# A second value piece among the transposes, a squaring on GpSimd and a new order at a group's end in a gated-slot-attention layer on eight cores

## The chip, the cores and the metric

The kernel runs as one launch on the 8 cores of one Trainium2 chip. Cores 2b and 2b+1 work on batch b and each writes the half of its tokens that it owns; the attention is computed on both. The metric is the device time of the slowest core in microseconds (us). It is 310.27 us before the change, the median of three runs (310.02, 310.27 and 311.79).

## What is computed

One decoder layer in fp32: attention, a mixture with four context experts and a feed-forward mixture, with a layer norm behind each. The change touches the attention alone. Cut to it, the reference is:

```python
B, T, HID = 4, 256, 256                  # of x
H, DK, DV, M, KW = 16, 128, 128, 128, 4
q, k = silu(conv4(h @ Wq, cq)), silu(conv4(h @ Wk, ck))   # conv4: causal, 4 taps per channel
v, w = silu(conv4(h @ Wv, cv)), l2norm(silu(conv4(h @ Ww, cv)))
g    = log_sigmoid(h @ Wf1 @ Wf2)
beta = sigmoid(h @ Wb)
def step(carry, xs):                     # a scan over the 256 tokens
    Sk, Sv = carry
    gt = exp(g_t);  bw = b_t[:, :, None] * w_t
    Sk = Sk * gt[:, :, None, :] + k_t[..., :, None] * bw[:, :, None, :]
    Sv = Sv * gt[..., None] + bw[..., None] * v_t[:, :, None, :]
    a  = softmax(einsum('bhd,bhdm->bhm', q_t, Sk) * SCALE)
    return (Sk, Sv), einsum('bhm,bhmd->bhd', a, Sv)
o = rmsnorm(o) * norm_w * sigmoid(h @ Wg1 @ Wg2 + bg2)
return o.reshape(...) @ Wo
```

## The kernel before

The 16 attention heads are worked in four **groups** of four (`G = 4`, `NS = 4`), counted h = 0 to 3. A tile holds 128 features or slots on the partitions and the 4 x 256 tokens of a group in 1024 columns, `T` = 256 columns a head. The scan is replaced by 8 **levels** that double the block length: the logits are a diagonal part (each token with itself) plus, per level, what the right half of a block sees of its left half.

Per group the engines run hand-written streams, in order, with semaphores between them:

- **Levels** (`a_level`, `t_level`, `s_level`): PE multiplies keys with queries (bank `MP`), transposes the decayed write weights (bank `TP`) and multiplies both (bank `SP_`). VectorE (DVE) masks the first (`mask`) and scales the last (`scale`), ScalarE (ACT) copies, and GpSimd (POOL) updates the decays (`update`) and adds the level's logits to `s_t` (`add`).
- **Softmax**: the logits are transposed, ACT takes exponentials tile by tile into `a_n` (L1084), and PE transposes each of the eight tiles back as soon as its exponential is done (L749). ACT and DVE copy the two banks into `a_t`.
- **Weights and outputs**: eight products with the scaled probabilities (L760, L787, L791; POOL and DVE scale them, L1535 and L1262), selected into `ws_t` by DVE (L1310), copied into `wd_t` and `wx_t` by ACT, and multiplied with the values (L808, L811).
- **End of a group**: `w_norms(h + 1)` sums the squares of the next group's write keys, ACT takes logarithm and exponential of them (L949, L954), DVE forms the write weights `bw_t` (L1201), PE sums the diagonal logits (`diagonal`, bank `SP_`), DVE multiplies them into `s_t` (`first_logits`, L1207), the outputs are normed (L1343) and transposed into `SP_` (L829), and DVE gates them into `og_t` (L1355). The product with Wo of a group is made one group later (`wo_product(h - 1)`, bank `J[1]`), and DVE adds it (`wo_add`, L1223).

Beside it the next group's projections are made. A **piece** is half of a kind (write keys, keys, queries, values, two gates): 4 products of 128x256, numbered 2 x kind + half, in bank `J[0]` or `J[1]`; `ORDER` sets where each goes. ACT applies the last tap of the convolution (`act_tap`, L919), DVE the other three (`dve_taps`, six instructions, L1168), and only then is the bank free for the next but one piece (`cvt`). One piece follows each level; the second value piece, `2 * T_V + 1`, stands behind the third of the eight weight products:

```python
                mm.then_inc(w_d, 1)
                if k == 3:
                    piece(2 * T_V + 1)
```

The squares of the next group's write keys are taken by ACT (`act_square`, L943). POOL then multiplies the write keys with beta (`w_beta`, L1468). `bw_t` needs both. `keep_warm` is a matmul whose result nobody reads. PE waits for the first logits (`s0s`) before it transposes the normed outputs, since these go into the bank that the logits are read from.

## Time and profile before

| | before |
|---|---|
| median of three runs | 310.27 us |
| profiled execution | 310.1 us |
| span of its slowest core (core 5), all cores | 308.2 us, 303.9 to 308.2 us |
| granted TensorE clock of core 5, all cores | 0.972, 0.972 to 0.987 of full speed |
| busy in the span: PE / DVE / ACT / POOL | 281.5 / 215.7 / 200.5 / 140.3 us |
| the same as shares | 91 / 70 / 65 / 46% |

The span runs from the first instruction of the slowest core to its last; 1.9 us lie around it. Where a row names a releaser behind "<-", the engine stood idle before the instruction for so long, and that engine's work ended the wait. A matmul's row counts two records where the program has one fp32 matmul of 128x256 or 128x128, and one for a transpose; ends of PE rows are modelled and reach a little into the next row, so the distance from start to start is the better measure. Times of groups 1 and 2 can be set on each other: the diagonal sums start at 92.29, 152.93 and 212.12 us in groups 0, 1 and 2.

### The profile page before, as it was taken

To read this page: it belongs to the slowest core of one execution; us is meant where nothing else is said; L and a number is where in the kernel's file an instruction comes from. 1 tells how busy PE (TensorE), PEld (TensorE's weight loads), DVE (VectorE), ACT (ScalarE), POOL (GpSimd) and SP (SyncE) were. 2 spreads that over 40 slices of the span, in tenths; PEclk is the share of its full clock that TensorE was granted. 3 is DMA by queue.
4 is the path that set the end of the run, shared out by engine and by line. 5 is a ranking of instruction groups with operands and counts; after the bars stand their busy time and mean duration, and the time that the engine had idled before them with its cause. 6 is when DMAs were issued, how large, how long until landed. Compare 5 with 4: busy or idle time off the path is not lost. (4 is left out here: it accounts for less than half of the span.)

```text
span 308.2 us, 6383 instructions; the slowest of 8 cores (303.9 to 308.2 us)
## 1 busy us (share of the span) xinstructions
PE 281.5 (91%) x2440; PEld 243.6 (79%) x2440; DVE 215.7 (70%) x456; ACT 200.5 (65%) x355; POOL 140.3 (46%) x120
## 2 busy tenths in 40 slices
PE   5999799999996999999999999999899698999594
PEld 5677598997974899979788998887688597878492
DVE  1486698986788699766998996769854655635562
ACT  1388989659597686695978848959775526223160
POOL 0004099732917785338188841662999270000000
PEclk9799999999999799999999999999999799999869
DMA  6958751231220122212012000002930000000000
GB/s 164 329 112 268 188 131 62 68 100 38 73 68 1 30 53 68 94 36 70 2 68 72 0 1 0 4 2 82 303 140 0 2 4 0 2 0 1 0 3 17
DMA packets 6255, 20.47 MB, mean 66 GB/s; under 512 B 832, under 2 KB 1360, under 8 KB 5968
## 3 DMA queue, kind: packets, MB, share of 16 engines
q1 hardware_dynamic: 6224, 20.05, 21.8%
q8 instruction: 20, 0.33, 0.4%
q14 instruction: 11, 0.09, 0.1%
HBM read 19.90 MB, written 0.15 MB: 65 GB/s over the span
## 5 line engine op out<-in xcount | busy, mean ns | idle before, releaser
L1168 DVE SCALAR_TENSOR_TENSOR pre<-j,taps_t,pre 128x255 f32<-128x255 f32 (+2 forms) x192 | 77.5, 473 | 16.2 <-ACT pre L919 16.2
L551 PE MATMUL j<-x_t,wts 128*128 128x256 f32 x256 | 62.1, 387 | 4.2 <-DVE pre L1168 2.1
L551 PEld LDWEIGHTS j<-x_t,wts 128*128 128x128 f32 x256 | 47.3, 192 | 14.1 <-issue 8.5
L1516 POOL TENSOR_TENSOR s_t<-s_t,tm_t 128x512 f32<-128x512 f32 x28 | 36.0, 1285 | 25.7 <-DVE tm_t L1254 25.5
L919 ACT ACTIVATE pre<-j,taps_t 128x256 f32<-128x256 f32 x64 | 26.7, 471 | 12.6 <-PE j L551 12.6
L1535 POOL TENSOR_TENSOR ap_t<-a_t,lev 128x512 f32<-128x512 f32 x16 | 21.1, 1338 | 26.2 <-ACT a_t L1087 26.2
L715 PE MATMUL s<-am_t,rt_t 128*128 128x128 f32 x224 | 29.7, 276 | 0.7 <-issue 0.4
L1254 DVE TENSOR_TENSOR tm_t<-s,lev 128x512 f32<-128x512 f32 x28 | 19.3, 690 | 13.6 <-PE s L715 13.6
L715 PEld LDWEIGHTS s<-am_t,rt_t 128*128 128x128 f32 x224 | 27.4, 192 | 1.4 <-DVE am_t L1237 1.1
L1047 ACT ACTIVATE rt_t<-t 128x512 f32<-128x512 f32 x28 | 16.4, 587 | 15.7 <-PE t L695 15.7
L679 PEld LDWEIGHTS m<-pre,ap_t 128*128 128x128 f32 x192 | 25.3, 196 | 1.3 <-ACT ap_t L970 0.2
L679 PE MATMUL m<-pre,ap_t 128*128 128x128 f32 x192 | 26.2, 280 | 0.0
L1548 POOL TENSOR_TENSOR sm<-sm 128x2 f32<-128x2 f32 (+1 forms) x3 | 2.0, 654 | 51.4 <-DVE sm L1375 51.4
L1493 POOL TENSOR_TENSOR lev<-lev 128x512 f32<-128x512 f32 x20 | 24.6, 1232 | 0.0
L1485 POOL TENSOR_TENSOR lev<-lev 128x512 f32<-128x512 f32 x20 | 22.7, 1137 | 0.8 <-ACT lev L1019 0.8
L1019 ACT ACTIVATE lev<-lev 128x1024 f32<-128x1024 f32 x20 | 21.6, 1082 | 0.0
L1468 POOL TENSOR_TENSOR pre<-pre,beta_b 128x1024 f32<-128x1024 f32 x4 | 9.5, 2363 | 23.1 <-DMA beta_b<-beta_scratch 23.1
L970 ACT ACTIVATE ap_t<-pre 128x512 f32<-128x512 f32 x24 | 15.2, 634 | 5.4 <-PE m L679 5.3
L1055 ACT ACTIVATE a_t<-lev 128x512 f32<-128x512 f32 x24 | 15.3, 636 | 5.0 <-POOL lev L1493 3.9
L1493 POOL TENSOR_TENSOR lev<-bw_t,pre 128x512 f32<-128x512 f32 x4 | 6.1, 1524 | 27.0 <-DVE bw_t L1201 27.0
L1237 DVE TENSOR_TENSOR am_t<-m,cst 128x512 f32<-128x512 f32 x24 | 16.4, 684 | 2.2 <-PE m L679 1.8
L924 ACT ACTIVATE pre<-pre 128x1024 f32<-128x1024 f32 x16 | 16.6, 1056 | 0.1
(201 smaller groups left out, 584.3 us busy)
## 6 DMA issues: line engine op xcount, KB each, us to landing
wts<-in_w_proj SPq DMA_DIRECT2D x16, 512.0 KB, 4.8
wts<-in_w_mix SPq DMA_DIRECT2D x1, 2259.0 KB, 10.8
wts<-in_w_low SPq DMA_DIRECT2D x8, 256.0 KB, 3.1
beta_b<-beta_scratch SPq DMA_DIRECT2D x4, 512.0 KB, 6.1
wo_t<-in_w_o SPq DMA_DIRECT2D x4, 512.0 KB, 7.0
pre<-in_w_ctx SPq DMA_DIRECT2D x1, 1024.0 KB, 7.3
cst<-in_consts SPq DMA_DIRECT2D x1, 608.0 KB, 10.3
lev<-in_w_setup SPq DMA_DIRECT2D x1, 272.0 KB, 6.3
```

What stands on the lines that cost most here:

```text
L551: mm = nc.tensor.matmul(out, wts[:, o:o + P], x_t[:, c * T:(c + 1) * T], start=(c == 0), stop=(c == DC - 1))
L679: mm = nc.tensor.matmul(out[:, b * P:(b + 1) * P], left_stationary(keys, kl_t, b, l), right_of_batch(queries, b, l), start=True, stop=True)
L715: mm = nc.tensor.matmul(out[:, b * P:(b + 1) * P], buf(rt_t, l)[:, b * P:(b + 1) * P], buf(am_t, l)[:, b * P:(b + 1) * P], start=True, sto ...
L919: nc.scalar.activation(pt(par, which)[:, s * T:(s + 1) * T], J[i % 2][:, j * T:(j + 1) * T], ACT.Copy, scale=tap_col(h, s, which, TAPS - 1 ...
L924: nc.scalar.activation(pt(par, which), pt(par, which), ACT.Silu).then_inc(vsl if which == T_V else sil, 1)
L1019: nc.scalar.activation(kept_pair(l, u), kept_pair(l - 1, u), ACT.Copy).then_inc(kpt, 1)
L1168: nc.vector.scalar_tensor_tensor(y[:, n:T], J[i % 2][:, j * T:(j + 1) * T - n], tap_col(h, s, which, TAPS - 1 - n), y[:, n:T], ALU.mult, A ...
L1254: nc.vector.tensor_tensor(compact(buf(tm_t, l), l), compact(SP_[l % 2][:, :], l), decay, ALU.mult).then_inc(sms, 1)
L1485: nc.gpsimd.tensor_tensor(halves(p_of(par, l), u)[:, :, 1, :], hp[:, :, 1, :], hp[:, :, 0, u - 1:u].to_broadcast([P, N // (2 * u), u]), AL ...
L1493: nc.gpsimd.tensor_tensor(halves(q_of(par, l), u)[:, :, 0, :], halves(qv, u)[:, :, 0, :], hp[:, :, 1, u - 1:u].to_broadcast([P, N // (2 * ...
L1516: nc.gpsimd.tensor_tensor(dst, dst, src, ALU.add).then_inc(sas, 1)
L1535: nc.gpsimd.tensor_tensor(compact(ap_t[:, k % APS * HALF:(k % APS + 1) * HALF], l), right(a_t[:, :], l), p_right(par, l), ALU.mult).then_i ...
```

## The change

It moves work and takes a little out:

- PE makes the second value piece of the next group one product at a time, behind the transposes 0, 2, 5 and 7 of the probabilities (`pe_value_step`, `VALUE_STEPS`; each product of two fp32 matmuls summed over `DC` is two steps). The two `keep_warm` there stay in the last group alone. With it, ACT's tap of that piece goes ahead of `act_values`, and DVE's taps go between the two products of queries and keys.
- POOL squares the write keys behind its last scaled probabilities and ahead of `w_beta`; ACT's squaring goes. ACT's activation of the queries goes ahead of `act_values`.
- At a group's end PE makes the product with Wo ahead of the diagonal sums, and the transposes of the normed outputs go into the banks `TP` (in all but the last group), so the wait for the first logits there goes. DVE norms the outputs ahead of the first logits and adds the Wo product behind the gating. New waits: `t_level` 2 and 3 for the gated outputs, `s_level` 1 and 2 for the first logits, the second piece of a later group for `wo_add`.
- At the end of group 0, which has no Wo product, PE makes the first two pieces of group 2 around the diagonal sums; the second of them leaves the first level of group 1.

```diff
+VALUE_STEPS = (0, 2, 5, 7)
...
+    turn_bank = lambda h, half: SP_[half] if h == G - 1 else TP[1 - half]
...
+            if i == 1 and h > 2:
+                pe.wait_ge(wo_a, h - 2)
...
+    def pe_value_step(pe, h, n):
+        i, which = 2 * T_V + 1, T_V
+        if n == 0:
+            pe.wait_ge(d_w[which], 16 * (h + 1))
+            pe.wait_ge(sgd, 4 * h + i - 3)
+        j, c = n // DC, n % DC
+        o = which * KIND_COLS + (c * NS + HP + j) * P
+        mm = nc.tensor.matmul(J[1][:, j * T:(j + 1) * T], wts[:, o:o + P], x_t[:, c * T:(c + 1) * T],
+                              start=(c == 0), stop=(c == DC - 1))
+        if n == HP * DC - 1:
+            mm.then_inc(proj, 1)
...
+                elif h > 0:
+                    pe.wait_ge(ogs, 2 * h + l - 3)
...
-                if is_first(h):
-                    pe.wait_ge(s0s, 2)
-                else:
-                    pe.wait_ge(ogs, 2 * h - 1)
+                pe.wait_ge(s0s, 2 * h + 1)
...
+                else:
+                    pe.wait_ge(s0s, 2 * h + 2)
...
-                if l < LEVELS:
+                if l < LEVELS and not (h == 1 and l == 1):
                     piece(ORDER[l])
...
+                if i in VALUE_STEPS and not last:
+                    pe_value_step(pe, h + 1, VALUE_STEPS.index(i))
 
             pe.wait_ge(sms, 8 * h + 8)
-            keep_warm(2, out=WB[0])
+            if last:
+                keep_warm(2, out=WB[0])
...
-                if k == 3:
-                    piece(2 * T_V + 1)
...
+            if not is_first(h):
+                wo_pieces()
+            if is_first(h):
+                pe_piece(pe, h + 2, 0)
             if not last:
                 diagonal(h + 1)
-            if not is_first(h):
-                wo_pieces()
-            if ahead:
+            if is_first(h):
+                pe_piece(pe, h + 2, 1)
+            elif ahead:
                 pe_piece(pe, h + 2, 0)
-            if not last:
-                pe.wait_ge(s0s, 2 * h + 4)
...
-                act_square(act, h + 1, nxt)
             act_silu(act, h, par, T_V)
             if not last:
                 act_silu(act, h + 1, nxt, T_K)
+                act_silu(act, h + 1, nxt, T_Q)
+                act_tap(act, h + 1, nxt, 2 * T_V + 1, ORDER.index(2 * T_V + 1))
             act_values(act, h)
...
                 qk_product(h + 1, nxt)
+                dve_taps(dve, h + 1, nxt, 2 * T_V + 1)
                 qk1_product(h + 1, nxt)
-                dve_taps(dve, h + 1, nxt, 2 * T_V + 1)
...
             if not last:
+                w = pt(1 - par, T_W)
+                pool.wait_ge(sil, 3 * (h + 1) + 1)
+                pool.wait_ge(aps, pool_products(h, 8))
+                nc.gpsimd.tensor_tensor(w2_t[:, :], w, w, ALU.mult).then_inc(w2s, 1)
                 w_beta(h + 1, 1 - par)
```

On PE, in every group but the last, from the transposes of the probabilities (L749, after the change L767) over the weight products (L760, then L781) to the transposes of the values (L618, then L635); `j<-x_t,wts` is a piece or a step of one. Before:

```order
L749 MATMUL m<-cst,am_t 128x128 x8
L564 MATMUL s<-cst 128x128 x2
L760 MATMUL s<-a_t,bw_t 64x64 x16
L760 MATMUL s<-ap_t,lev 64x32 x16
L760 MATMUL t<-ap_t,lev 64x32 x32
L551 MATMUL j<-x_t,wts 128x256 x4
L760 MATMUL s<-ap_t,lev 64x32 x32
L618 MATMUL m<-cst,pre 128x128 x8
```

After the change, on the same engine at the same place:

```order
L767 MATMUL m<-cst,am_t 128x128
L570 MATMUL j<-x_t,wts 128x256
L767 MATMUL m<-cst,am_t 128x128 x2
L570 MATMUL j<-x_t,wts 128x256
L767 MATMUL m<-cst,am_t 128x128 x3
L570 MATMUL j<-x_t,wts 128x256
L767 MATMUL m<-cst,am_t 128x128 x2
L570 MATMUL j<-x_t,wts 128x256
L781 MATMUL s<-a_t,bw_t 64x64 x16
L781 MATMUL s<-ap_t,lev 64x32 x16
L781 MATMUL t<-ap_t,lev 64x32 x32
L781 MATMUL s<-ap_t,lev 64x32 x32
```

The four products of the piece have moved from between the weight products into the transposes, and the two `keep_warm` (`s<-cst`) are gone.

On PE at the end of group 0, from the diagonal sums (`s<-tm_t,ones_f`) over the transposes of the normed outputs (L829, then L850) to the second level of group 1. Before:

```order
L591 MATMUL s<-tm_t,ones_f 128x512 x2
L551 MATMUL j<-x_t,wts 128x256 x4
L829 MATMUL s<-cst,am_t 128x128 x8
L679 MATMUL m<-pre,ap_t 128x128 x4
L695 MATMUL t<-cst,a_t 128x128 x4
L591 MATMUL s<-qk_t,ones_f 128x512
L551 MATMUL j<-x_t,wts 128x256 x4
L679 MATMUL m<-pre,ap_t 128x128 x4
```

After, at the same place:

```order
L555 MATMUL j<-x_t,wts 128x256 x4
L608 MATMUL s<-tm_t,ones_f 128x512 x2
L555 MATMUL j<-x_t,wts 128x256 x4
L850 MATMUL t<-cst,am_t 128x128 x8
L696 MATMUL m<-pre,ap_t 128x128 x4
L714 MATMUL t<-cst,a_t 128x128 x4
L608 MATMUL s<-qk_t,ones_f 128x512
L696 MATMUL m<-pre,ap_t 128x128 x4
```

One piece has moved ahead of the diagonal sums, the piece of the first level has moved ahead of the transposes, and these now go to a bank `t`.

On DVE at the end of groups 1 and 2, from the write weights (`bw_t`) to the gated outputs (`og_t`) and the Wo sum (`res_t`). Before:

```order
L1201 TENSOR_TENSOR bw_t<-pre,rt_t 128x1024
L1207 TENSOR_TENSOR s_t<-s,bw_t 128x512 x2
L1335 TENSOR_REDUCE sm<-a_t 128x4 x2
L1340 SCALAR_TENSOR_TENSOR sm<-sm 128x8
L1343 TENSOR_TENSOR am_t<-m,sm 128x512 x2
L1223 TENSOR_TENSOR res_t<-j,res_t 128x512
L1355 SCALAR_TENSOR_TENSOR og_t<-s,nw_t,pre 128x512 x2
```

After, at the same place:

```order
L1220 TENSOR_TENSOR bw_t<-pre,rt_t 128x1024
L1353 TENSOR_REDUCE sm<-a_t 128x4 x2
L1358 SCALAR_TENSOR_TENSOR sm<-sm 128x8
L1361 TENSOR_TENSOR am_t<-m,sm 128x512 x2
L1226 TENSOR_TENSOR s_t<-s,bw_t 128x512 x2
L1372 SCALAR_TENSOR_TENSOR og_t<-t,nw_t,pre 128x512 x2
L1242 TENSOR_TENSOR res_t<-j,res_t 128x512
```

The two products of the first logits have moved behind the norm, and the Wo sum behind the gating.

## Rows read from the trace of the kernel before

**Rows 1.** Windows: start:end, length, PE, PEld, DVE, ACT, POOL busy (x), PEclk, DMA
```profile
161.00:180.00 19.00, 19.00 (x132) 17.57 (x131) 17.14 (x38) 15.88 (x30) 15.45 (x15) 1.00 0.14 43
220.00:235.00 15.00, 13.73 (x111) 12.38 (x110) 8.66 (x13) 12.29 (x22) 14.55 (x14) 1.00 0.39 143
```

**Rows 2.** Timeline of PE, group 1: start, us, line, tile, [idle before]
```profile
133.33 2.05 PE L749 MATMUL m<-cst,am_t 128*128 128x128 f32 x8
...
136.16 1.15 PE L760 MATMUL s<-a_t,bw_t 128*64 128x64 f32 x32 [0.33 <-ACT a_t L1087]
...
140.01 1.99 PE L551 MATMUL j<-x_t,wts 128*128 128x256 f32 x8
141.94 2.06 PE L760 MATMUL s<-ap_t,lev 128*64 128x32 f32 x64
...
147.95 1.02 PE L591 MATMUL s<-rt_t,ones_f 128*128 128x512 f32 x2
...
152.93 1.96 PE L591 MATMUL s<-tm_t,ones_f 128*128 128x512 f32 x4 [0.42 <-ACT rt_t L949]
154.72 3.62 PE L644 MATMUL j<-wo_t,og_t 128*128 128x256 f32 x16
...
159.90 1.04 PE L829 MATMUL s<-cst,am_t 128*128 128x128 f32 x8
```

**Rows 3.** Timeline of PE, end of group 0 and start of group 1
```profile
94.08 1.89 PE L551 MATMUL j<-x_t,wts 128*128 128x256 f32 x8
98.94 1.16 PE L829 MATMUL s<-cst,am_t 128*128 128x128 f32 x8 [2.97 <-DVE am_t L1343]
...
109.47 1.05 PE L679 MATMUL m<-pre,ap_t 128*128 128x128 f32 x8
```

**Rows 4.** Windows, the stretch behind that wait (columns as in rows 1)
```profile
99.00:105.00 6.00, 6.00 (x28) 5.00 (x29) 3.50 (x7) 5.25 (x9) 3.80 (x4) 0.72 0.01 3
```

**Rows 5.** Timeline of PE, end of group 2
```profile
218.79 1.16 PE L829 MATMUL s<-cst,am_t 128*128 128x128 f32 x8 [1.25 <-DVE am_t L1343]
```

**Rows 6.** Timeline of ACT, group 1
```profile
132.82 2.18 ACT L1084 ACTIVATE am_t<-t,sm 128x128 f32<-128x128 f32 x8
...
149.37 0.84 ACT L919 ACTIVATE pre<-j,taps_t 128x256 f32<-128x256 f32 x2
...
152.68 1.15 ACT L954 ACTIVATE rt_t<-rt_t 128x512 f32<-128x512 f32 x2
```

**Rows 7.** Timeline of DVE, group 1
```profile
146.19 0.73 DVE L1310 COPY_PREDICATED ws_t<-msk,t 128x256 f32<-128x256 uint8 x1 [1.63 <-PE t L760]
147.12 1.23 DVE L1190 TENSOR_TENSOR tm_t<-pre 128x1024 f32<-128x1024 f32 x1 [0.20 <-ACT pre L924]
148.26 1.53 DVE L1193 TENSOR_TENSOR qk_t<-pre 128x512 f32<-128x512 f32 x1
150.24 2.43 DVE L1168 SCALAR_TENSOR_TENSOR pre<-j,taps_t,pre 128x255 f32<-128x255 f32 x6 [0.45 <-ACT pre L919]
...
153.93 1.23 DVE L1201 TENSOR_TENSOR bw_t<-pre,rt_t 128x1024 f32<-128x1024 f32 x1
...
157.76 0.46 DVE L1340 SCALAR_TENSOR_TENSOR sm<-sm 128x8 f32<-128x8 f32 x1
158.74 1.29 DVE L1343 TENSOR_TENSOR am_t<-m,sm 128x512 f32<-128x512 f32 x2 [0.52 <-ACT sm L1127]
```

**Rows 8.** Timeline of POOL, group 1
```profile
142.81 2.36 POOL L1468 TENSOR_TENSOR pre<-pre,beta_b 128x1024 f32<-128x1024 f32 x1
148.20 1.04 POOL L1485 TENSOR_TENSOR lev<-pre 128x512 f32<-128x512 f32 x1 [3.03 <-PE s L791]
...
156.71 1.49 POOL L1520 TENSOR_TENSOR bwg_t<-bw_t,pre 128x512 f32<-128x512 f32 x1
158.16 1.04 POOL L1485 TENSOR_TENSOR lev<-lev 128x512 f32<-128x512 f32 x1
```

**Rows 9.** Source view of L1193: duration in ns, shortest/median/longest, first and last start
```profile
L1193 DVE TENSOR_TENSOR qk_t<-pre x4: 683/1527/1528, 34.0 to 207.5; 128x512 f32<-128x512 f32 x4
```

More of the change, by code:

```diff
@@ L828, in body @@
                 for i in range(4 * half, 4 * half + 4):
-                    mm = nc.tensor.transpose(SP_[half][:, i % 4 * P:(i % 4 + 1) * P], a_n[:, i * P:(i + 1) * P], ident)
+                    mm = nc.tensor.transpose(turn_bank(h, half)[:, i % 4 * P:(i % 4 + 1) * P], a_n[:, i * P:(i + 1) * P],
+                                             ident)
                 mm.then_inc(ont, 1)
@@ L1095, in body @@
                 act_silu(act, h + 1, nxt, T_K)
+                act_silu(act, h + 1, nxt, T_Q)
+                act_tap(act, h + 1, nxt, 2 * T_V + 1, ORDER.index(2 * T_V + 1))
             act_values(act, h)
-            if not last:
-                act_silu(act, h + 1, nxt, T_Q)
             tiles = lambda x, w: x.rearrange("p (i t) -> p i t", t=w)
@@ L1109, in body @@
             nc.scalar.activation(wx_t[:, :], WB[8][:, :], ACT.Copy).then_inc(wxs, 1)
-            if not last:
-                act_tap(act, h + 1, nxt, 2 * T_V + 1, ORDER.index(2 * T_V + 1))
             nc.scalar.preload_act_table_set("natural_log_exp_and_others")
@@ L1205, in first_logits @@
             dve.wait_ge(bws, h + 1)
-            for half in range(2):
+            for half in HALF_ORDER:
                 nc.vector.tensor_tensor(s_t[:, half * HC:(half + 1) * HC], SP_[half][:, :],
@@ L1330, in body @@
                 bw_product(h + 1, nxt)
-                first_logits(h + 1)
             for half in range(2):
@@ L1346, in body @@
                                         ALU.mult).then_inc(ons, 1)
-            if not is_first(h) and not last:
-                wo_add(h - 1, J[1])
-            if not is_first(h):
+            if not last:
+                first_logits(h + 1)
+            if last:
                 dve.wait_ge(wo_d, h)
@@ L1355, in body @@
                 nc.vector.scalar_tensor_tensor(og_t[:, half * HC:(half + 1) * HC],
-                                               SP_[half][:, :], nw_t[:, 0:1],
+                                               turn_bank(h, half)[:, :], nw_t[:, 0:1],
                                                pt(par, T_S)[:, half * HC:(half + 1) * HC],
                                                ALU.mult, ALU.mult).then_inc(ogs, 1)
-            if last:
-                wo_add(h - 1, TP[1])
+            if not is_first(h):
+                wo_add(h - 1, TP[1] if last else J[1])
         heads(dve, body)
```

## The prediction, as it was put on record

> **What bounds the kernel now.** I read the windows by stage first, then the timelines of the four engines over a whole group, then the source view of one instruction. The windows [rows 1] show who sets the pace: in the levels of group 2 PE is busy for 19.00 of 19.00 us and DVE for 17.14, so PE sets it and DVE is close behind. In the levels of the last group, which has no projections beside it, it is POOL: 14.55 of 15.00 us, against 13.73 on PE. A microsecond won at the end of groups 0 and 1 therefore counts if PE reaches the next levels earlier, and at the end of group 2 if POOL does. POOL's chain there starts from the write weights (L1201), which L1493 reads.
>
> The reader should see four holes. In the transposes of the probabilities [rows 2] eight of them take 2.05 us, while eight without a wait take 1.04 us at L829: they follow ACT's exponentials, eight in 2.18 us [rows 6]. Behind them PE stands 0.33 us for ACT's copy. At the diagonal sums it stands 0.42 us for ACT's logarithm [rows 2]. At the transposes of the normed outputs it stands 2.97 us in group 0 [rows 3] and 1.25 us in group 2 [rows 5], both for DVE's norm. And behind the 2.97 us the granted clock is 0.72 over six microseconds [rows 4], a mix of the levels of 2.4 and 1.2 GHz, where the levels of group 2 have 1.00 [rows 1]. At full clock that work would be done 6.00 x 0.28 = 1.7 us sooner.
>
> All times below are on the clock of group 1; group 0 lies 154.72 - 94.08 = 60.64 us before it by the ends of the diagonal sums [rows 2, 3].
>
> **Value piece.** Between the weight products the piece costs 141.94 - 140.01 = 1.93 us of PE [rows 2], 1.72 us elsewhere (1.89 us busy at 94.08 less the overlap of some 0.17 us that a modelled end has [rows 3]). A step of it is a quarter, 0.43 to 0.48 us. One exponential comes each 0.27 us (2.18 / 8), a transpose takes about 0.11 us. Laid out from 133.33 (transpose, step, two transposes, step, three, step, two, step), the last transpose ends near 135.5 to 135.65 where it now ends near 135.25, so ACT's copy and the first weight product come 0.3 us late; the fourth step hides under the copy. The two `keep_warm` cost nothing now (PE waited behind them) and save nothing. PE gains 1.93 - 0.3 = 1.65 us and reaches the key sums at 147.95 - 1.65 = 146.3.
>
> **Squares on POOL.** POOL has not squared before; nearest is `w_beta`, the same 128x1024 tile in fp32, 2.36 us [rows 8]. Bounds: the 1.04 us of L1485 for half the elements, doubled, is 2.1 us; two such products of 1.49 us (L1520) are 3.0 us. I take 2.36. The five products ahead end 0.3 us later, at 143.1, the squares at 145.5, and PE asks at 146.3: 0.8 us of cover, 0.2 at the upper bound. Without cover each 0.1 us would be paid in three groups.
>
> **DVE and ACT up to the write weights.** The last selection on DVE waits 1.63 us for a PE product [rows 7], so it moves with PE and ends at 146.19 + 0.73 - 1.65 = 145.27. The query-key product (1.14 us from start to start) then meets POOL's squares. What that costs the trace shows: L1193 takes 0.683 us when POOL is idle and 1.53 us three times [rows 9]; in group 1 it starts at 148.26 while POOL runs L1485 from 148.20 to 149.24 [rows 7, 8], so it stood until POOL was done. Who goes first when POOL has the next instruction ready? The small L1340 starts at 157.76 under POOL's L1520, which ends at 158.20, and is done at 158.22, although the next POOL instruction follows at 158.16 and takes its usual 1.04 us [rows 7, 8]. So the waiting DVE instruction gets in between. I take that: products at 145.5 to 146.65, `w_beta` behind them to 149.0, taps (PSUM and one SBUF input, not held up in rows 7) 2.35 us to 149.0, the second product now 0.68 us to 149.7, then the 1.34 us that stand between the taps' end (152.59) and L1201: 151.05. ACT's exponentials end 6.91 us behind the selection [rows 6, 7], less the 0.85 us tap that moves away: 145.27 + 6.06 = 151.35. The write weights start at 151.35 instead of 153.93: 2.6 us sooner. The norm follows, without the first logits ahead of it (two instructions, about 1.25 us, like L1343's two): 158.74 - 2.6 - 1.25 = 154.9, its first half done at 155.55.
>
> The Trainium skill (SBUF — State Buffer, "Who interferes with whom") says that a VectorE instruction with two SBUF inputs contends with a GpSimd instruction that reads SBUF, and that whichever starts second waits for the whole of the first. It speaks against putting more work on POOL here, and the three long L1193 agree with it; rival A takes it to its end.
>
> **Group 1.** PE's Wo product fills the 0.42 us wait at the diagonal sums (ACT's logarithms end near 150.2, PE is through with the outputs at 150.85). PE gains 1.65 + 0.42 = 2.1 us: the transposes start at 157.8 and the norm is done. They need no wait for the first logits. The next level's transpose needs the first gated half; it is ready at 157.8 + 0.45 + 0.75, when PE is still in the level's first product. **2.1 us.**
>
> **Group 2.** No piece stands ahead of the transposes: Wo (3.46 us: 5.18 from 154.72 to 159.90 less a piece) and the sums (1.79) end at 156.1, the norm's first half at 155.55. The wait of 1.25 us is gone and PE is 3.5 us ahead. But the first logits (156.2 to 157.45) and the gating (to 158.15) come after it, PE then waits some 0.2 to 0.5 us for its bank, and POOL's chain, which binds the last group, starts with the write weights: **2.6 us.**
>
> **Group 0.** PE: key sums at 85.7, outputs through at 90.2, piece, sums, piece to 95.45; norm from 94.3, first half at 94.9. The transposes start at 95.45 without a wait instead of 98.94. Now DVE is late: norm to 95.5, logits to 96.75, gating 0.65 each (PE's next transpose waits 0.2 us, to 97.45), mask and scale of the first level to 99.55, taps to 101.9. The piece that follows the second level needs that bank; PE is there at 101.05 and waits about 1 us. Behind it (1.72 us) the product that now starts at 109.47 [rows 3] starts at 103.7: **5.8 us.** Check from the other side: 2.97 + 0.42 + 1.65 + 1.7 of clock = 6.7, less the new waits of 0.2 and 1.0, is 5.5. If the clock falls all the same, 1.7 us of it are lost.
>
> **Sum.** 5.8 + 2.1 + 2.6 = 10.5 us off the profiled execution's 310.1: 299.6. The median of the runs lies 0.17 us above that execution, so I forecast 299.8 us.
>
> **Rival A: POOL keeps the port.** `w_beta` starts straight behind the squares and DVE's product waits for both, until 147.85. The write weights come 2.05 us later than forecast; group 0 keeps 3.75 us, group 1 1.6 (the Wo product waits 0.5 us for the taps), group 2 0.5: 5.85 us, 304.4 us. For it: the 1.53 us of L1193. Against it: L1340 got in between two POOL instructions. POOL's next instruction starts before the last one has ended (158.16 against 158.20), which could give it the turn. The Trainium skill (SBUF — State Buffer, "Who interferes with whom") lets the issue order decide; by that rule too the turn would go to whichever the hardware counts as issued first, and L1340 is the one case here that shows it.
>
> **Rival B: the steps do not fit among the transposes.** If each step pays another 0.2 us behind a transpose, the first weight product comes 0.8 us later still in three groups: 302.2 us. For it: near the same place the piece took 1.93 instead of 1.72 us.
>
> **Rival C, slower: POOL's squares hold the key sums.** They stand ahead of everything at the group's end. To lose what is won, 10.5 / 3 = 3.5 us a group, the squares must end 4.3 us later than I put them, that is take 6.7 us instead of 2.36; at 7.8 us the kernel takes 313.4. For it: POOL's durations move with DVE (1.04 to 1.5 us for one size). Against it: no DVE instruction with two SBUF inputs stands between 143.1 and 145.3.
>
> **Numbers.** My forecast, 297.5 to 302, has 0.6; A 0.17; B 0.1; C 0.03; more gain than I see (the second query-key product and the norm sooner) 0.06; the change moving next to nothing, because another engine paces the levels, 0.04. The range 297 to 304.5 leaves out some of A, C and the last: it holds about 0.8. A measurement of this kernel can tell about 1% from no change. Faster by over 1% (under 307.2) are the forecast, A, B and the larger gain less a margin for what I missed: 0.9; within 1% 0.06; slower by over 1% 0.04.
>
> **What would show it.** In the profile after: no wait of PE at the transposes of the normed outputs, a granted clock of 1.00 at the start of group 1, a wait of about 1 us at its second piece; the piece's steps inside the transposes with the first weight product 0.3 us later; POOL's squares near 2.4 us and done before PE asks; the first query-key product under 1.5 us, the second 0.7 (A: the first near 3.5); the write weights 2.6 us sooner in each group. The forecast is wrong if PE waits at the key sums, if DVE's product waits through `w_beta`, or if the levels of group 1 run slower than before.

## Result and profile after

The changed kernel takes 300.78 us, the median of four runs (300.49 to 301.62), beside 310.14 us of the kernel before (309.88 to 311.79): a ratio of 0.969, 95% interval 0.966 to 0.973. A second set of six runs on another chip gave 299.90 us and 0.969 (0.964 to 0.974). The forecast was 299.8. Executions in which the cores of one die ran at a lower clock throughout are left out of all times here, and of the one such profile used, that of the kernel with both parts back, cores 0 to 5 are read, which this did not touch.

| | before | after |
|---|---|---|
| profiled execution | 310.1 us | 301.6 us |
| span of the slowest core, all cores | 308.2, 303.9 to 308.2 | 299.8 (core 0), 295.6 to 299.8 |
| PE / DVE / ACT / POOL busy | 281.5 / 215.7 / 200.5 / 140.3 | 276.5 / 214.6 / 198.5 / 148.8 |

The page of after, the first lines of its parts and the clock by slices:

```profile
span 299.8 us, 6363 instructions; the slowest of 8 cores (295.6 to 299.8 us)
PE 276.5 (92%) x2428; PEld 240.9 (80%) x2428; DVE 214.6 (72%) x456; ACT 198.5 (66%) x352; POOL 148.8 (50%) x123
PEclk9999999999999999999999999999999799999869
```

Below, the **time of a group** is from its first transpose of the probabilities to that of the next group; for group 2 it ends at the transposes of the last group's logits. In the kernel before these are 133.33 [rows 2] and its like one group on. Medians over the eight cores:

| | before | after | won | forecast |
|---|---|---|---|---|
| group 0 | 60.63 | 55.09 | 5.54 | 5.8 |
| group 1 | 59.19 | 57.61 | 1.58 | 2.1 |
| group 2 | 47.93 | 44.75 | 3.18 | 2.6 |
| sum | | | 10.30 | 10.5 |

The time fell by 9.36 us only. The first transpose of group 0, ahead of which the change does hardly anything, starts at 70.2 to 73.0 us on the cores of before and at 70.9 to 73.9 on those of after. On the slowest core of each the three groups won 9.6 us, and that start came 1.2 us later.

The windows of after, core 0: the end of group 0, and those that stand to the diagonal sums of their group as [rows 1]:

```profile
99.00:105.00 6.00, 5.01 (x32) 4.24 (x33) 5.58 (x12) 5.79 (x10) 6.00 (x6) 1.00 0.12 43
163.59:182.59 19.00, 18.87 (x140) 17.89 (x139) 16.90 (x38) 13.26 (x25) 11.44 (x12) 1.00 0.01 1
215.97:230.97 15.00, 13.06 (x107) 11.90 (x105) 8.04 (x12) 9.40 (x17) 14.48 (x14) 1.00 0.29 109
```

The clock of 0.72 [rows 4] is 1.00 now. PE still sets the pace in the levels of group 2 (18.87 of 19.00 us) and POOL in the last group (14.48 of 15.00).

PE's timeline in after, core 0, the ends of groups 0 and 1 and of group 2:

```profile
96.81 1.04 PE L850 MATMUL t<-cst,am_t 128*128 128x128 f32 x8
98.98 0.63 PE L714 MATMUL t<-cst,a_t 128*128 128x128 f32 x4 [0.23 <-DVE og_t L1372]
103.68 1.97 PE L555 MATMUL j<-x_t,wts 128*128 128x256 f32 x8 [0.99 <-DVE pre L1187]
...
129.35 0.30 PE L767 MATMUL m<-cst,am_t 128*128 128x128 f32 x1
132.56 1.15 PE L781 MATMUL s<-a_t,bw_t 128*64 128x64 f32 x32 [0.34 <-ACT a_t L1109]
136.29 0.75 PE L781 MATMUL s<-ap_t,lev 128*64 128x32 f32 x18
137.68 1.58 PE L781 MATMUL s<-ap_t,lev 128*64 128x32 f32 x46 [0.65 <-issue]
143.22 1.02 PE L608 MATMUL s<-rt_t,ones_f 128*128 128x512 f32 x2
151.07 1.88 PE L608 MATMUL s<-tm_t,ones_f 128*128 128x512 f32 x4
154.52 1.04 PE L850 MATMUL t<-cst,am_t 128*128 128x128 f32 x8
...
209.81 1.04 PE L850 MATMUL t<-cst,am_t 128*128 128x128 f32 x8
212.10 0.63 PE L714 MATMUL t<-cst,a_t 128*128 128x128 f32 x4 [0.35 <-DVE og_t L1372]
```

The transposes of the normed outputs wait in no group, where they waited 2.97 us [rows 3] and 1.25 us [rows 5]. The key sums (L608, `s<-rt_t`) and the diagonal sums (L608, `s<-tm_t`) wait for nothing. New are the waits of 0.23 and 0.99 us in group 0 and of 0.35 us behind group 2, and one that nobody foresaw: 0.65 us put down to "issue" (time in which the engine waited for nothing that the profile shows) in the middle of a weight product of group 1. I call it the **hole**. The eight cores have 0.37 to 1.03 us of it in group 1, and core 0 alone 0.21 us in group 0 too. So group 0 is read on core 5, which has none there.

Core 5 of after in group 0: PE's first transpose, first weight product and key sums, then DVE; last, one row of DVE from group 1 of core 0:

```profile
72.75 0.30 PE L767 MATMUL m<-cst,am_t 128*128 128x128 f32 x1
75.95 1.15 PE L781 MATMUL s<-a_t,bw_t 128*64 128x64 f32 x32 [0.34 <-ACT a_t L1109]
85.70 1.02 PE L608 MATMUL s<-rt_t,ones_f 128*128 128x512 f32 x2
...
84.47 1.30 DVE L1209 TENSOR_TENSOR tm_t<-pre 128x1024 f32<-128x1024 f32 x1
88.03 1.51 DVE L1212 TENSOR_TENSOR qk_t<-pre 128x512 f32<-128x512 f32 x1
90.80 1.22 DVE L1220 TENSOR_TENSOR bw_t<-pre,rt_t 128x1024 f32<-128x1024 f32 x1
94.17 1.29 DVE L1361 TENSOR_TENSOR am_t<-m,sm 128x512 f32<-128x512 f32 x2 [0.52 <-ACT sm L1146]
...
142.00 2.90 DVE L1209 TENSOR_TENSOR tm_t<-pre 128x1024 f32<-128x1024 f32 x1
```

POOL on the same two cores, group 0 of core 5 and group 1 of core 0:

```profile
82.79 1.89 POOL L1558 TENSOR_TENSOR rt_t<-pre 128x1024 f32<-128x1024 f32 x1
84.83 3.17 POOL L1485 TENSOR_TENSOR pre<-pre,beta_b 128x1024 f32<-128x1024 f32 x1
87.95 1.05 POOL L1502 TENSOR_TENSOR lev<-pre 128x512 f32<-128x512 f32 x1
...
139.42 1.90 POOL L1558 TENSOR_TENSOR rt_t<-pre 128x1024 f32<-128x1024 f32 x1
141.46 2.36 POOL L1485 TENSOR_TENSOR pre<-pre,beta_b 128x1024 f32<-128x1024 f32 x1
```

In group 0 DVE's query-key product (L1209) starts 0.36 us ahead of POOL's `w_beta` (L1485) and is quick, and `w_beta` stretches from 2.36 us [rows 8] to 3.17. In group 1 `w_beta` starts 0.54 us ahead and takes 2.36, and the product takes 2.90. All cores agree but one: on core 0 in group 0 the product starts 0.03 us behind `w_beta` and is still the quick one (1.25 us, `w_beta` 3.50). The second product (L1212) takes 1.51 us behind POOL's L1502, which starts 0.08 us ahead of it.

### The profile page after: what moved, and what is told of

Its sections match the earlier page's. It is cut to its first block and busy times, and to the rows that moved or that the text cites. A ratio compares the mean times of both kernels' runs of the same rounds, so it can differ in the third digit from the quotient of the medians.

```text
span 299.8 us, 6363 instructions; the slowest of 8 cores (295.6 to 299.8 us)
## 1 busy us (share of the span) xinstructions
PE 276.5 (92%) x2428; PEld 240.9 (80%) x2428; DVE 214.6 (72%) x456; ACT 198.5 (66%) x352; POOL 148.8 (50%) x123
## 5 line engine op out<-in xcount | busy, mean ns | idle before, releaser
L555 PE MATMUL j<-x_t,wts 128*128 128x256 f32 x232 | 57.3, 392 | 4.7 <-DVE pre L1187 2.9
L555 PEld LDWEIGHTS j<-x_t,wts 128*128 128x128 f32 x232 | 43.6, 196 | 14.4 <-issue 9.0
L696 PEld LDWEIGHTS m<-pre,ap_t 128*128 128x128 f32 x192 | 24.6, 191 | 1.7 <-issue 1.0
L696 PE MATMUL m<-pre,ap_t 128*128 128x128 f32 x192 | 25.4, 275 | 0.0
L1502 POOL TENSOR_TENSOR lev<-lev 128x512 f32<-128x512 f32 x20 | 22.9, 1144 | 0.0
L1485 POOL TENSOR_TENSOR pre<-pre,beta_b 128x1024 f32<-128x1024 f32 x4 | 11.4, 2845 | 22.8 <-ACT rt_t L965 22.3
L1041 ACT ACTIVATE lev<-lev 128x1024 f32<-128x1024 f32 x20 | 22.4, 1122 | 0.0
```

What stands on the lines that cost most here:

```text
L555: mm = nc.tensor.matmul(out, wts[:, o:o + P], x_t[:, c * T:(c + 1) * T], start=(c == 0), stop=(c == DC - 1))
L696: mm = nc.tensor.matmul(out[:, b * P:(b + 1) * P], left_stationary(keys, kl_t, b, l), right_of_batch(queries, b, l), start=True, stop=True)
L1041: nc.scalar.activation(kept_pair(l, u), kept_pair(l - 1, u), ACT.Copy).then_inc(kpt, 1)
L1502: nc.gpsimd.tensor_tensor(halves(p_of(par, l), u)[:, :, 1, :], hp[:, :, 1, :], hp[:, :, 0, u - 1:u].to_broadcast([P, N // (2 * u), u]), AL ...
```

## Experiments

The theory from the forecast: three savings that add up, the piece's 1.65 us per group, PE's waits at a group's end, and the write weights sooner because the tap leaves ACT's chain. The rivals after the result: the piece or the new end does it all; the squares on GpSimd carry some of it; the missing 0.5 us of group 1 belong to that group's work, or to where the program's code lies. Ratios are to the kernel before, run on the same chip.

### The value piece put back

```diff
-                if i in VALUE_STEPS and not last:
-                    pe_value_step(pe, h + 1, VALUE_STEPS.index(i))
...
+                if k == 3:
+                    piece(2 * T_V + 1)
```

> The changed kernel with the second value piece made again in one go behind the third weight product; everything else stays changed. By the prediction's terms each of three groups pays 1.93 us among the weight products and gets about 0.4 us back in front of them (first weight product 2.8 us behind the first transpose instead of 3.2): 300.8 + 4.6 = 305.4 us. The changed kernel has a hole of 0.4 to 0.9 us without a releaser inside the fourth or fifth weight product of group 1 on every core. If that hole comes from too many short products in a row, it goes when the longer products of the piece stand between them: then only 304.5 us, and no hole. If the hole comes from data, it stays: 305.4 us.

305.56 us, ratio 0.988 (0.982 to 0.993). The groups take 56.74, 58.55 and 46.39 us: 1.65, 0.94 and 1.64 more than in the changed kernel. The piece is worth 1.65 us where the forecast put 1.65, but less in group 1, where the hole is gone along with the gain. On four cores one group took 1.5 us more still; what that is the kernel with both parts back shows.

### The squares put back on ScalarE

```diff
+                act_square(act, h + 1, nxt)
...
-                nc.gpsimd.tensor_tensor(w2_t[:, :], w, w, ALU.mult).then_inc(w2s, 1)
```

> The changed kernel with the squares of the write keys back on ScalarE, behind the tap of the first value piece; GpSimd does not square. If GpSimd's squares are under cover and ScalarE's 0.95 us are too (it waits 0.75 us before it copies the values): within 0.5 us of 300.8. If ScalarE is what ends last before the write weights, as its exponentials ending 0.1 us before DVE starts them suggest: 0.2 to 0.95 us more in each of three groups, 301.4 to 303.6 us. If GpSimd's squares hold something up after all: faster, 299.5 us. On DVE the first query-key product should start without GpSimd's squares ahead of it, and the second should take 0.7 us instead of 1.5.

299.96 us, ratio 0.970 (0.964 to 0.975); groups 55.09, 57.55 and 44.74 us, those of the changed kernel within 0.06. The squares are worth nothing on either engine. DVE's second product takes 0.68 us here instead of 1.51, and the write weights of group 0 start 18.06 us behind the first transpose all the same.

### The old end of a group

The order of PE and DVE at a group's end, the banks of the transposes and the waits are those of before, and the piece that group 0 made ahead of the transposes is back in the first level of group 1; the value piece stays among the transposes.

```diff
-    turn_bank = lambda h, half: SP_[half] if h == G - 1 else TP[1 - half]
+    turn_bank = lambda h, half: SP_[half]
...
+            if not last:
+                diagonal(h + 1)
             if not is_first(h):
                 wo_pieces()
...
+            if not last:
+                pe.wait_ge(s0s, 2 * h + 4)
...
                 bw_product(h + 1, nxt)
+                first_logits(h + 1)
```

> The changed kernel with the old order at a group's end: diagonal sums ahead of the Wo product, first logits ahead of the norm, transposes into the bank of the logits behind a wait for them, no second piece ahead in group 0. The value piece and the squares stay as changed. By the prediction's terms the wait at the transposes of group 0 comes back at 2 to 3 us, with a granted clock near 0.72 behind it (1.7 us), the wait of 0.42 us at the diagonal sums comes back in groups 0 to 2, and the wait of 1 us at group 1's second piece goes: 300.8 + 2.5 + 1.7 + 0.42 x 2 - 1.0 = 304.8 us, and up to 305.5 if group 2 loses 0.5 us too. If the order at the end is worth nothing beside the piece (the rival), it stays within 1 us of 300.8.

303.85 us, the median of three runs, ratio 0.982 (0.973 to 0.990). Groups 1 and 2 take 58.14 and 45.39 us, 0.53 and 0.64 more than in the changed kernel. Group 0 takes 56.5 us on three cores and 57.8 to 58.1 on five: 1.4 more, and 1.3 to 1.6 on top where the clock falls behind the wait that is back. PE on core 5, where it falls, at the end of group 0; then on core 0 at the end of group 1:

```profile
97.06 1.94 PE L849 MATMUL s<-cst,am_t 128*128 128x128 f32 x8 [2.76 <-DVE am_t L1361]
...
154.37 1.16 PE L849 MATMUL s<-cst,am_t 128*128 128x128 f32 x8 [0.38 <-DVE am_t L1361]
```

The window 98 to 104 us of core 5, whose columns are those of [rows 1]:

```profile
98.00:104.00 6.00, 6.00 (x34) 5.32 (x33) 4.40 (x9) 4.27 (x8) 4.12 (x5) 0.83 0.01 3
```

Eight transposes take 1.94 us there against 1.04 in after. The second row shows where group 1 loses: the hole is there too (0.21 to 1.19 us), DVE's product waits through `w_beta` behind it, the write weights start 19.7 us behind the first transpose instead of 18.06, and with the old order PE waits for the norm that follows them.

### Both parts put back, without and with `keep_warm`

Both edits above together, squares and the new places on ACT and DVE kept. In the second kernel the two `keep_warm` stand behind the transposes of every group, as before the change:

```diff
-            if last:
-                keep_warm(2, out=WB[0])
+            keep_warm(2, out=WB[0])
```

> The changed kernel with the value piece back behind the third weight product and with the old order at a group's end; the squares on GpSimd, ScalarE's and VectorE's new places for activation, tap and taps stay. If the two parts add up (each put back alone cost 4.8 and 3.8 us), the time is 300.8 + 4.8 + 3.8 = 309.4 us, and what stays is worth 0.8 us. Rival, the parts that stay are worth some 2 us of their own (write weights sooner): 308 us. Rival, each part hides a piece of the other's loss: 310 us or more.

> The kernel with both parts put back (value piece and end of a group), and with the two keep_warm behind the transposes of the probabilities again in every group, as before the change. Without them some cores fell to a clock near 0.5 behind the transposes in one or two groups, and each such fall cost 1.5 us. Clock theory: with keep_warm no core falls there; on cores without a fall the groups took 59.8, 58.5 and 47.05 us, 2.4 us less than before the change, so the time is 307.7 us. Then the remaining parts (order on ScalarE and VectorE, write weights sooner) are worth some 2.4 us by themselves, and in the changed kernel the steps of the piece do what keep_warm did. Rival, keep_warm has nothing to do with it: the falls stay and the time is 310.4 us, as with both parts back and no keep_warm.

Without `keep_warm` the time is that of the kernel before (308.63 to 310.71 us in four runs), ratio 1.000 (0.997 to 1.004); with it 306.75 us, ratio 0.990 (0.987 to 0.993). Windows of two microseconds from the first transpose of group 0, first of core 3 without `keep_warm`, then of core 5 with it; the clock is the third number from the end:

```profile
72.38:74.38 2.00, 2.00 (x8) 1.08 (x8) 0.95 (x2) 1.66 (x7) 0.00 (x0) 1.00 0.01 2
74.38:76.38 2.00, 1.22 (x28) 1.21 (x29) 1.36 (x5) 1.89 (x3) 1.18 (x1) 0.78 0.00 0
76.38:78.38 2.00, 2.00 (x44) 2.00 (x42) 1.15 (x3) 2.00 (x4) 2.00 (x3) 0.50 0.00 0
```

```profile
73.94:75.94 2.00, 2.00 (x10) 1.23 (x11) 0.95 (x2) 1.66 (x7) 0.00 (x0) 1.00 0.00 0
75.94:77.94 2.00, 1.67 (x46) 1.51 (x45) 1.36 (x5) 1.89 (x3) 1.18 (x1) 1.00 0.00 0
77.94:79.94 2.00, 2.00 (x77) 2.00 (x74) 1.57 (x5) 2.00 (x4) 2.00 (x3) 1.00 0.04 8
```

On core 3 PE stands 0.78 us between the transposes and the first weight product, the clock goes to 0.50 (1.2 GHz), and the group takes 1.5 us more (26.90 instead of 25.38 us to its normed outputs). It fell so in group 0 or 2 on three of the six cores, in no group of any core with `keep_warm`, and in none with the value steps, where PE stands 0.34 us. The four long groups of the kernel with the piece put back are the same thing: PE stands 0.78 us there as well, and the clock is 0.50 right behind. So the steps also did the work of the two `keep_warm` that they replaced; the forecast put these at nothing, which holds only with the steps in their place. With `keep_warm` the groups take 58.13 (59.7 where the clock falls at the end of group 0), 58.54 and 47.06 us: 0.65 and 0.87 us in groups 1 and 2 are won with neither the piece nor the new end.

### Only the order on ScalarE and VectorE, in the kernel before

```diff
+                act_silu(act, h + 1, nxt, T_Q)
+                act_tap(act, h + 1, nxt, 2 * T_V + 1, ORDER.index(2 * T_V + 1))
             act_values(act, h)
-            if not last:
-                act_silu(act, h + 1, nxt, T_Q)
...
-            if not last:
-                act_tap(act, h + 1, nxt, 2 * T_V + 1, ORDER.index(2 * T_V + 1))
...
+                dve_taps(dve, h + 1, nxt, 2 * T_V + 1)
                 qk1_product(h + 1, nxt)
-                dve_taps(dve, h + 1, nxt, 2 * T_V + 1)
```

> The kernel before the change with one thing of it alone: ScalarE's activation of the queries and its tap of the second value piece ahead of the values, and VectorE's taps between the two query-key products; squares on ScalarE, piece and end of a group as before. Theory: the tap's 0.84 us leaves the chain to the logarithms, so these end 0.9 us sooner against TensorE, its wait of 0.42 us at the diagonal sums goes, and the write weights start 0.9 us sooner: 0.65 us in group 1, 0.87 in group 2, and 0.9 (on cores whose clock falls at the end of group 0) to 2.5 us in group 0: 306.8 to 307.7 us, as the kernel with both other parts back and keep_warm (306.75). Rival, the squares on GpSimd carry that gain: 309 to 310 us.

307.13 us, ratio 0.990 (0.987 to 0.993). The two products, the tap and the diagonal sums of this kernel, core 5, group 1 (PE, then ACT, then DVE):

```profile
151.09 1.88 PE L591 MATMUL s<-tm_t,ones_f 128*128 128x512 f32 x4
...
141.53 0.83 ACT L919 ACTIVATE pre<-j,taps_t 128x256 f32<-128x256 f32 x2
149.39 0.69 ACT L949 ACTIVATE rt_t<-s,sm 128x512 f32<-128x512 f32 x1
...
148.96 0.68 DVE L1191 TENSOR_TENSOR qk_t<-pre 128x512 f32<-128x512 f32 x1
151.79 1.23 DVE L1199 TENSOR_TENSOR bw_t<-pre,rt_t 128x1024 f32<-128x1024 f32 x1 [0.82 <-ACT rt_t L954]
```

The tap runs while ACT waits for the values, PE's 0.42 us at the diagonal sums [rows 2] is gone, and the write weights start 19.72 us behind the first transpose (132.07) where they did 20.60 before [rows 2, 7]. Groups 1 and 2 take 58.54 and 47.05 us, as with both parts back. The reordering is worth 0.65 and 0.88 us there. In group 0 it is worth 0.85 us on the five cores whose clock falls at its end (59.77) and 2.5 on the three others (58.12). With that the change is taken apart:

| won, us | group 0 | group 1 | group 2 |
|---|---|---|---|
| order on ACT and DVE (before, to this alone) | 0.85 | 0.65 | 0.88 |
| piece among the transposes (put back, to changed) | 1.65 | 0.94 | 1.64 |
| new end of a group (both back with `keep_warm`, to piece put back) | 1.39 | 0.0 | 0.66 |
| clock no longer falling at the end of group 0 | 1.65 | | |
| sum | 5.54 | 1.59 | 3.18 |
| measured | 5.54 | 1.58 | 3.18 |

The sums had to agree, since each step starts from the kernel in which the last one ended. The test is the other order, the end taken out last: there the piece wins 1.66, 0.40 and 1.67 us (both back with `keep_warm`, to old end) and the new end 1.39, 0.53 and 0.64. Groups 0 and 2 do not depend on the order. Group 1 does: with the piece the hole comes and makes the write weights late, and the new end then saves PE the wait for them.

### The second query-key product ahead of POOL

```diff
                     pool.wait_ge(sgd, 4 * h + 2)
+                    pool.wait_ge(qks, 2 * h + 2)
```

> The changed kernel with one wait more on GpSimd: the first decay product of a group waits for VectorE's second query-key product, which in the changed kernel takes 1.51 us because that GpSimd product starts 0.08 us ahead of it. Expected: the second product takes 0.7 us and VectorE is free 0.8 us sooner. My theory: the write weights wait for ScalarE's exponentials too, which end only 0.1 us before them, so they start at most 0.1 us sooner and the time stays within 0.4 us of the changed kernel's (300.4 to 301.2). Rival, the missed step is why the write weights came 2.1 instead of 2.6 us sooner: they start 0.5 us sooner and the time falls by up to 1.5 us, to 299.3.

299.63 us, ratio 0.967 (0.965 to 0.969), groups 55.08, 57.59 and 44.73 us: those of the changed kernel. DVE of this kernel, core 0, group 0:

```profile
87.86 0.67 DVE L1212 TENSOR_TENSOR qk_t<-pre 128x512 f32<-128x512 f32 x1
90.60 1.23 DVE L1220 TENSOR_TENSOR bw_t<-pre,rt_t 128x1024 f32<-128x1024 f32 x1 [0.74 <-ACT rt_t L976]
```

The product takes 0.67 us instead of 1.51, and DVE then waits 0.74 us for ACT's exponentials: the write weights start 18.06 us behind the first transpose, as they do on core 5 of after. The 2.1 us that the expectation gives them are those of core 0, which its hole delays. The missed step cost no group anything. The time's 1.15 us against the first set of the changed kernel is a difference between sets: the second set gave 299.90.

### Moving PE's code

What holds PE for 0.65 us within one product? Neither semaphore nor engine is named, so I looked at DMA. In after, core 0, 135.2 to 136.4 us, the queue of instructions moved a packet just ahead of the hole (columns: packets, MB, share):

```profile
q8 instruction: 1, 0.02, 5.0%
```

By its record the packet runs from 135.33 to 136.29 us, and PE goes on at 137.68. On core 5 it ends at 135.04 and PE goes on at 136.43, 1.39 us later in both. The eight kernels that have such holes show 48 of over 0.1 us in these products, and PE goes on 1.20 to 1.55 us behind the end of a packet in each. Most packets are followed by no hole. The page's 19 such packets carry 0.31 MB, 16 KB each. To see whether the hole goes with the place in the program, small products were put into PE's prologue, 32, 48 and 16 of them:

```diff
+        for _ in range(32):
+            nc.tensor.matmul(J[1][0:2, 0:2], ones_f[:, 0:2], ones_f[:, 0:2], start=True, stop=True)
```

> The changed kernel with 32 tiny matmuls (2x2, some 30 ns each) more in the prologue, where PE waits about 2 us for its first weights; they only move every later PE instruction in the program's instruction blocks. If the hole of 0.4 to 0.9 us in group 1's weight products is PE waiting for its own instructions (a 16 KB packet of the instruction queue ends 1.3 to 1.4 us before PE goes on, on three cores), the hole moves to another place or goes, and the time changes by between -0.9 and +0.9 us. If it comes from data or semaphores, it stays where it is, 1.4 us into the fourth weight product of group 1, and the time stays at 300.8 us within 0.3.

> The changed kernel with 48 products of 2x2 in the prologue of TensorE: every later place of its program moves by 96 matmul records (a 16 KB packet of its instruction queue is 256 instructions, 128 matmuls with their weight loads). Fetch theory: a hole comes where such a block ends inside the small weight products. By the offsets seen with none and with 32, 48 puts the ends outside them in all three groups: no wait put down to issue over 0.2 us there, group 1 about 56.9 us (transposes to transposes, where the changed kernel has 57.6), groups 0 and 2 as in the changed kernel (55.1, 44.75), the time about 300.0 us. Rival, the hole belongs to the work of group 1 (a read after a write, a bank): group 1 stays at 57.6 us and the time at 300.8.

> The same with 16 products, half way between the changed kernel (hole of 0.4 to 1.0 us in group 1, hardly one in group 0) and 32 (0.8 to 1.6 us in group 0, none in group 1). Fetch theory: the hole moves with the program, so it is seen in part in both groups, group 1 between 56.9 and 57.6 us and group 0 between 55.1 and 56.7 us; the time 300.3 to 301.5 us. Rival, the padding acts otherwise (by the time at which the groups start): groups as in one of the two others.

| products | time, ratio | group 0, all cores | group 1, all cores |
|---|---|---|---|
| 0 | 300.78, 0.969 (0.966 to 0.973) | 55.07 to 55.49 | 57.57 to 58.18 |
| 16 | 300.36, 0.971 (0.966 to 0.975) | 55.20 to 56.75 | 56.87 to 56.89 |
| 32 | 300.48, 0.971 (0.968 to 0.974) | 56.71 to 56.96 | 56.87 to 56.89 |
| 48 | 299.94, 0.968 (0.967 to 0.970) | 55.07 to 55.10 | 56.87 to 57.08, one core 57.63 |

Group 2 takes 44.7 us in all. PE with 32 products, core 2, the same weight products of group 0 (hole) and of group 1 (none):

```profile
77.98 2.03 PE L783 MATMUL t<-ap_t,lev 128*64 128x32 f32 x63
81.61 0.19 PE L783 MATMUL t<-ap_t,lev 128*64 128x32 f32 x1 [1.59 <-issue]
...
134.94 2.07 PE L783 MATMUL t<-ap_t,lev 128*64 128x32 f32 x64
136.80 2.07 PE L783 MATMUL s<-ap_t,lev 128*64 128x32 f32 x64
```

The work of both groups is the same, and the hole moves from one to the other with the place of the code: it does not belong to group 1. With 48 it is gone from group 0; in group 1 six cores have lost it, one takes 0.2 us more than they do, and on one it is still 0.54 us. With 16 I expected part of it in both groups; it was only in group 0. Without it, group 1 takes 56.88 us and has won 2.31.

### The changed kernel again, and 48 products with POOL's wait

> The changed kernel as it is, beside the two other kernels of this set on the same chip: 300.8 us, a hole of 0.4 to 1.0 us put down to issue in the weight products of group 1.

> The changed kernel with 48 small products in TensorE's prologue and GpSimd's wait for the second query-key product, each of which was run alone (300.0 and 299.6 us). Fetch theory: group 1 at 56.9 us on nearly all cores; the wait adds nothing to any group, since the write weights wait for ScalarE: 300.0 us, 0.5 to 0.8 below the changed kernel beside it. Rival, the wait is worth what its run alone seemed to show: 299.0 us or less.

299.90 us, ratio 0.969 (0.964 to 0.974), and 299.80 us, 0.968 (0.965 to 0.970). Group 1 takes 57.70 and 56.88 us, so the 0.8 us is won there. The time doesn't show it: in the profiled executions the first transpose of group 0 comes at 70.4 to 72.9 us without and at 71.7 to 74.5 with the products, which themselves run for 2.5 us, largely while weights are still loaded. A version that beats the changed kernel by more than the runs differ was not found.

## Why the forecast was near, point by point

That the groups won 10.30 us where 10.5 were forecast is partly luck: groups 0 and 1 stayed 0.3 and 0.5 us short, group 2 went 0.6 us beyond, and the causes have little to do with each other.

- **Value piece: right, by two errors that cancel.** 1.65 us forecast, 1.65 and 1.64 measured in groups 0 and 2. The first weight product comes 75.95 - 72.75 = 3.20 us behind the first transpose where it came 2.83 behind it [rows 2]: 0.37 late, not 0.3. From there to the key sums it took 147.95 - 136.16 = 11.79 us [rows 2] and takes 85.70 - 75.95 = 9.75: the piece had cost 2.04 us, not 1.93. Rival B falls.
- **Squares on POOL: right that they cost nothing.** They take 1.89 us, below the bound of 2.1, and no key sum waits. The run with the squares on ACT shows that they win nothing either. Rival C falls.
- **Who gets in between POOL's instructions: right in groups 0 and 2, wrong in group 1.** The query-key product went ahead of `w_beta` as L1340 did [rows 8]. In group 1, where the hole made PE and so DVE later, `w_beta` had begun 0.54 us ahead and DVE stood through it: 2.90 us, rival A's mechanism, and one of the forecast's own signs of being wrong. With 48 small products, where the hole is gone, the product goes ahead in group 1 too. The loss was covered there: DVE's gating still waited for PE. The Trainium skill (SBUF — State Buffer, "Who interferes with whom") says that whichever starts second waits for the whole of the first; the 2.90 us agree, and so do the 3.17 us of `w_beta` behind a product that starts first. The 3.50 us of core 0 agree only if DVE counts as first though its record starts 0.03 us later.
- **Second query-key product 0.68 us: wrong.** 1.51 us in groups 0 and 2. The forecast let POOL's next product pass ahead of it without a time for when that would start; `w_beta`, stretched by DVE's own product, ended just then. It cost nothing, as the run with the wait and the one with the squares on ACT show.
- **Write weights 2.6 us sooner: right in groups 0 and 2, wrong in group 1.** They start 90.80 - 72.75 = 18.05 us behind the first transpose instead of 20.60: 2.55 sooner, and 2.4 to 2.5 in group 2. In group 1, behind the hole and DVE's wait for `w_beta`, it is 19.73, so 0.9 sooner. On core 0, which has a hole in group 0 too, it is 18.48 in that group. The norm's products start 94.17 - 72.75 = 21.42 us behind it instead of 158.74 - 133.33 = 25.41 [rows 2, 7]: 4.0 sooner, forecast 3.85.
- **Group 1, 2.1 us: one of its two terms was put in the wrong place, and one loss was missed.** "PE's Wo product fills the 0.42 us wait at the diagonal sums" names an edit that was not needed: the wait goes when ACT's activation and tap and DVE's taps move alone, for 0.65 us, and on top of that the new end wins nothing as long as the piece stands behind the third weight product. Whether the Wo product would have filled the wait by itself was not run. The missed loss is the hole in PE's instruction stream, 0.7 to 1.3 us. Without it the group wins 2.31.
- **Group 0, 5.8 us: right to 0.3.** No wait at the transposes, a clock of 1.00, new waits of 0.23 and 0.99 us where 0.2 and about 1 were forecast. The clock's 1.7 us measured 1.65.
- **Group 2, 2.6 us: too low by 0.6.** The write weights came 2.4 to 2.5 us sooner, but "POOL's chain, which binds the last group, starts with the write weights" left out that the chain had waits of its own. POOL in the kernel before, core 5, from the write weights on:

```profile
214.43 1.53 POOL L1493 TENSOR_TENSOR lev<-bw_t,pre 128x512 f32<-128x512 f32 x1 [5.99 <-DVE bw_t L1201]
220.15 1.28 POOL L1485 TENSOR_TENSOR lev<-lev 128x512 f32<-128x512 f32 x1 [0.25 <-ACT lev L1019]
222.97 1.30 POOL L1516 TENSOR_TENSOR s_t<-s_t,tm_t 128x512 f32<-128x512 f32 x1 [0.30 <-DVE tm_t L1254]
```

And POOL in after, core 0:

```profile
206.67 1.52 POOL L1510 TENSOR_TENSOR lev<-bw_t,pre 128x512 f32<-128x512 f32 x1 [3.11 <-DVE bw_t L1220]
214.55 1.32 POOL L1533 TENSOR_TENSOR s_t<-s_t,tm_t 128x512 f32<-128x512 f32 x1
```

From the write weights' reader to the first added logits it took 222.97 - 214.43 = 8.54 us, and takes 214.55 - 206.67 = 7.88: the waits of 0.25 and 0.30 us for ACT and DVE are gone, and 0.66 us more are won. That is the new end's share: it is 7.88 us in the kernel with the piece put back and 8.53 in that with the old end, where PE reaches the key sums as early (12.95 us behind the first transpose) but its transposes of the normed outputs start 5.7 us behind the write weights as before, and not 4.5 as with the new end.

## What to carry to other kernels

Where two edits might each remove a wait, take the parts apart before crediting one, and in both orders: here a single reordering on ScalarE and VectorE carried 1% of the 3.1%, and one part's share of group 1 hung on the other part. Filling TensorE's wait with work that has to be done anyway paid twice here, since it also kept the granted clock up; taking out the `keep_warm` cost nothing only because the steps stood in its place. A stretch of many small products may run out of instructions: look at waits put down to "issue" and at the instruction queue's packets beside them. And read more than the slowest core: core 0 alone had a hole in group 0, and its rows would have made a step that was right look wrong.

## What the runs showed of the hardware

- **Instruction packets.** Within small matmuls (64 instructions of 128x32 in 2.07 us) PE stood 0.1 to 1.6 us with no engine behind it, and went on 1.20 to 1.55 us after the end of a 16 KB packet of the instruction queue, 48 times of 48. Moving the code by 32 products moved the hole from group 1 to group 0. That the packet is what PE waits for is inferred from the two; the loading itself was not varied. The Trainium skill (Advanced Engine Details and Errata, "ISA Cache") gives a line of the instruction cache as 16 KB, 256 instructions; the 16 KB of a packet agree.
- **Granted clock.** It fell to 0.50 (1.2 GHz) on some cores and not on others of the same execution behind PE's wait of 0.78 us at the weight products, and behind its 2.7 to 3.0 us at the end of group 0: on eight of eight cores before the change, on five with the new order on ACT and DVE alone, on none once the wait was gone. A fall cost 1.3 to 1.65 us; on core 1 of before it lasted longer and cost 1.2 us more.
- **POOL and DVE.** Where a DVE product of 128x1024 started 0.26 to 0.39 us ahead of POOL's product of that size (group 0, seven cores), it took 1.25 to 1.33 us and POOL's 3.16 to 3.21. Where POOL's started 0.25 to 0.94 us ahead (group 1, eight cores), it took 2.36 us and DVE's 2.50 to 3.19. With the records 0.03 us apart, POOL's first, DVE's was the quick one (core 0).
